# Cross-attention and 4-bit FFN on eight cores: GpSimd weighs part of the early weights, the softmax reciprocals are widened by 0/1 products, x1 is remade at the end, the half tile uses two array parts, and the start has a new order

## What was changed

Six things change together. For tiles 0 to 5 DVE weighs only the gate and up columns, and GpSimd the down columns, in two instructions; for tiles 0 to 2 DVE weighs gate and up apart. The denominators of softmax(q) are gathered as a 64x128 array and spread by products with a 0/1 matrix, in place of two copies and eight turns for each sequence. The copy of x1 from PSUM on ACT goes; x1 is worked out from the normalised rows near the end. The half tile becomes the last but one, and its `down` uses rows 0 to 63 of the array for one sequence and 64 to 127 for the other. TensorE gets products whose results nobody reads (`keep_warm`), 20 at the start, and 8 and 4 ahead of `gate_up(0)`. The order of transfers, of DVE, of ACT and of TensorE at the start is new.

```diff
+    REST = FULL - 1
...
+    def shared(k):
+        return k <= 5
+    def parts(k):
+        if shared(k):
+            return [(0, GU), (GU, 2 * GU)] if k <= 2 else [(0, 2 * GU)]
+        return pieces(k)
+    def weighed(k, i=None):
+        return sum(len(parts(j)) for j in range(k)) + (len(parts(k)) if i is None else i + 1)
...
+        gather = sb("gather", [P, HT * (HALF + HEADS)])
+        spread = sb("spread", [HALF, HT, P])
+        rden = [sb(f"rden{b}", [HALF, P]) for b in range(B)]
...
+                    sp.wait_ge(w_ready, weighed(k - SCALE_SLOTS))
+                    if shared(k - SCALE_SLOTS):
+                        sp.wait_ge(down_ready, k - SCALE_SLOTS + 1)
...
+            load_x(0)
+            load_piece(0)
+            load_ctx(0)
+            load_x(1)
+            load_ctx(1)
             fetch_scales(0)
-            load_codes(0)
+            load_piece(1)
+            load_piece(2)
+            load_codes(1)
             copy_scales(0)
             fetch_scales(1)
-            load_codes(1)
+            load_codes(2)
             copy_scales(1)
             fetch_scales(2)
-            load_codes(2)
+            load_codes(3)
...
+            def weigh_down(k):
+                pool.wait_ge(bend7_done, count(k))
+                v = w[k % SLOTS][:, 2 * GU:COLS]
+                nc.gpsimd.tensor_scalar(v, v, OFFSET, None, ALU.add).then_inc(down_shifted, 1)
+                pool.wait_ge(down_shifted, k + 1)
+                pool.wait_ge(scale_in[k % SCALE_SLOTS], 16 * (EACH - 1) * (k // SCALE_SLOTS + 1))
+                nc.gpsimd.tensor_tensor(v, v, scale[k % SCALE_SLOTS][:, 2 * GU:COLS], ALU.mult).then_inc(down_ready, 1)
             for i in range(2):
                 for b in range(B):
                     inverse_root(i, b)
+            for k in range(TILES):
+                if shared(k):
+                    weigh_down(k)
...
-            def copy_x1(b):
+            def x1_again(b):
+                act.wait_ge(x2_turned, 2 * B)
+                act.wait_ge(std_ready, b + 1)
                 act.wait_ge(x2a_ready, b + 1)
-                nc.scalar.copy(x1[b][:, :], pair[b]).then_inc(x1_copied, 1)
+                act.wait_ge(x2b_ready, b + 1)
+                nc.scalar.activation(x2[b][:, :], x2[b][:, :], ACT.Identity, bias=mv[1][b][:, 0:1], scale=std[b][:, :]).then_inc(x1_ready, 1)
...
+            bend1(0, 0)
             exp_q(0)
+            exp_k(0)
             copy_ctxT(0)
-            exp_k(0)
+            copy_expkT(0)
             exp_q(1)
-            bend1(0, 0)
+            copy_ctxT(1)
+            bend1(0, 1)
+            bend1(0, 2)
             exp_k(1)
-            copy_expkT(0)
-            bend1(0, 1)
-            copy_ctxT(1)
-            widen_b(0)
-            bend1(0, 2)
             bend6(0, 0)
-            widen_b(1)
             bend7(0, 0)
+            bend1(1)
             copy_expkT(1)
+            power2(1)
+            normalise_b(0)
             bend6(0, 1)
-            bend1(1)
-            power2(1)
             bend6(0, 2)
-            bend7(0, 1)
-            bend7(0, 2)
-            copy_x1(0)
-            normalise_b(0)
             bend1(2)
+            bend6(1)
             normalise_b(1)
             copy_xTa(0)
             copy_xTa(1)
-            bend6(1)
+            bend7(0, 1)
+            bend7(0, 2)
             bend7(1)
-            copy_x1(1)
             bend1(3)
             power2(3)
+            bend6(2)
             silu_gate(0)
-            bend6(2)
             bend7(2)
             bend1(4)
+            silu_gate(1)
             bend6(3)
-            silu_gate(1)
             bend7(3)
             bend1(5)
             power2(5)
...
+            for b in range(B):
+                x1_again(b)
...
-                a, b = pieces(k)[i]
-                dve.wait_ge(bend7_done, count(k, i))
+                a, b = parts(k)[i]
+                dve.wait_ge(bend7_done, count(k, min(i, len(pieces(k)) - 1)))
                 dve.wait_ge(scale_in[k % SCALE_SLOTS], 16 * (EACH - 1) * (k // SCALE_SLOTS + 1))
-                nc.vector.scalar_tensor_tensor(wt(k, i), wt(k, i), OFFSET, scale[k % SCALE_SLOTS][:, a:b], ALU.add, ALU.mult).then_inc(w_ready, 1)
+                v = w[k % SLOTS][:, a:b]
+                nc.vector.scalar_tensor_tensor(v, v, OFFSET, scale[k % SCALE_SLOTS][:, a:b], ALU.add, ALU.mult).then_inc(w_ready, 1)
...
+                    dve.wait_ge(half_ready, 3)
+                    v = inter[k % 2][0:HALF, 0:C]
+                    nc.vector.tensor_tensor(v, silu[k % 2][0:HALF, 0:C], v, ALU.mult).then_inc(half_gated, 1)
+                    nc.vector.tensor_tensor(inter[k % 2][HALF:P, C:T], silu[k % 2][HALF:P, C:T], pGU[k % 2][HALF:P, 0, C:T],
+                                            ALU.mult).then_inc(inter_ready, 1)
...
             stats(0, 0)
             shift(0, 0)
             max_k(0)
+            power2(0, 0)
+            log3(0, 0)
             stats(0, 1)
-            rsum_k(0)
+            rden_q(0)
             shift(0, 1)
             max_k(1)
-            rden_q(0)
-            power2(0, 0)
-            log3(0, 0)
             power4(0, 0)
             log5(0, 0)
-            rden_q(1)
-            rsum_k(1)
+            soft_q(0)
             power2(0, 1)
             log3(0, 1)
+            power2(0, 2)
             power4(0, 1)
-            power2(0, 2)
-            soft_q(0)
             log5(0, 1)
+            rden_q(1)
+            rsum_k(0)
+            mask_kv(0)
             log3(0, 2)
-            mask_kv(0)
-            weigh(0, 0)
+            power4(0, 2)
+            log5(0, 2)
+            stats(1, 0)
+            rsum_k(1)
             soft_q(1)
-            stats(1, 0)
-            power4(0, 2)
             shift(1, 0)
-            log5(0, 2)
+            normalise_a(0)
             mask_kv(1)
-            normalise_a(0)
             log3(1)
             power4(1)
+            log5(1)
             stats(1, 1)
-            log5(1)
+            copy_xTb(0)
             shift(1, 1)
             normalise_a(1)
-            copy_xTb(0)
+            weigh(0, 0)
+            copy_xTb(1)
             power2(2)
             weigh(0, 1)
-            copy_xTb(1)
-            weigh(0, 2)
             log3(2)
+            weigh(1, 0)
             power4(2)
-            weigh(1)
             log5(2)
+            weigh(1, 1)
             log3(3)
             power4(3)
             gated(0)
             log5(3)
-            weigh(2)
+            weigh(2, 0)
+            weigh(2, 1)
             power2(4)
             log3(4)
+            gated(1)
             power4(4)
-            gated(1)
+            log5(4)
             weigh(3)
-            log5(4)
             for k in range(4, TILES):
...
-                pe.wait_ge(masks_ready, 1)
+                pe.wait_ge(gather_ready, 1)
                 for t in range(HT):
-                    i = pe.matmul(pDen[b][:, t * HEADS:(t + 1) * HEADS], expq[b][:, t * P:(t + 1) * P], headsel[:, :],
-                                  start=True, stop=True)
+                    i = pe.matmul(pDen[b], gather[:, t * HALF:(t + 1) * HALF], expq[b][:, t * P:(t + 1) * P],
+                                  start=(t == 0), stop=(t == HT - 1))
                 i.then_inc(den_done, 1)
-            def turn_rden(b):
-                pe.wait_ge(rdenwa_ready, b + 1)
+            def spread_rden(b):
+                pe.wait_ge(rden_ready, b + 1)
+                pe.wait_ge(spread_ready, 1)
                 if b:
                     pe.wait_ge(softq_ready, 1)
                 else:
                     pe.wait_ge(ctxT_ready, 1)
-                turn(pRdenT[b], rdenw[b], range(HT // 2))
-                pe.wait_ge(rdenwb_ready, b + 1)
-                turn(pRdenT[b], rdenw[b], range(HT // 2, HT)).then_inc(rden_turned, 1)
+                for t in range(HT):
+                    i = pe.matmul(pRden[b][:, t * P:(t + 1) * P], spread[:, t, :], rden[b][:, :], start=True, stop=True)
+                i.then_inc(rden_spread, 1)
...
+            def keep_warm(place, n):
+                for _ in range(n):
+                    pe.matmul(place[:, 0:P], ident[:, :], ident[:, :], start=True, stop=True)
             pe.wait_ge(ident_ready, 1)
+            keep_warm(pair[3], 20)
             turn_ctx(0)
             denominators(0)
             turn_expk(0)
+            turn_ctx(1)
+            spread_rden(0)
+            k_times_v(0)
             denominators(1)
-            turn_ctx(1)
-            k_times_v(0)
+            put_x(0)
             turn_expk(1)
-            turn_rden(0)
-            put_x(0)
-            turn_rden(1)
             attend(0)
+            spread_rden(1)
             k_times_v(1)
+            turn_x2(0)
             put_x(1)
             attend(1)
-            turn_x2(0)
+            pe.wait_ge(kvs_ready, 2)
+            keep_warm(pair[3], 8)
             turn_x2(1)
+            pe.wait_ge(xTa_ready, 1)
+            pe.wait_ge(xTb_ready, 1)
```

(160 more changed lines are left out.)

3 lines of the change are left out of this document (removed).

## The computation

```python
x = x + xattn(layernorm(x), ctx, ctx)      # softmax(q) over 16 channels of a head, softmax(k) over 1024 columns
x = x + ffn(layernorm(x))                  # output

def ffn(x):                                # H = 1024, I = 2752, weights as 4-bit codes and block scales
    Wg = dequant_nf4(gate_codes, gate_scales)      # NF4[code] * scale, one scale for 64 inputs
    Wu = dequant_nf4(up_codes, up_scales)
    Wd = dequant_nf4(down_codes, down_scales)
    inter = silu(x @ Wg.T) * (x @ Wu.T)
    return inter @ Wd.T
```

## Where the time went without the edit

| what | value |
|---|---|
| device time, median of 3 runs | 279.95 us (279.83 to 280.66) |
| profiled execution: its time / span of its slowest core | 280.24 us / 278.5 us |
| spans of the eight cores | 276.2 to 278.5 us |
| busy: PE / DVE / ACT / POOL | 92% / 83% / 82% / 2% |
| chain that ended last, by engine | PE 81%, ACT 7%, DVE 4%, issue 3%, DMA 3% |
| 10 to 20 us: DVE / ACT busy | 7.55 / 7.43 us of 10 |
| 40 to 50 us: PE / DVE / ACT busy, granted clock | 4.17 / 9.49 / 8.09 us of 10, 0.57 |
| 70 to 100 us: PE / DVE / ACT busy, DMA share | 30.00 / 29.70 / 29.87 us of 30, 0.98 |

### Profiler output for the unedited kernel

One profiled execution on the slowest core, in us unless ns is written; L12 is line 12 of the kernel. 1 busy time (PEld: TensorE's weight loads), 2 busy tenths in 40 slices (PEclk: granted clock), 3 DMA queues, 4 the chain that ended last, 5 costly groups with the idle time before them and its releaser, 6 DMA issues.

```text
span 278.5 us, 2646 instructions; the slowest of 8 cores (276.2 to 278.5 us)
## 1 busy us (share of the span) xinstructions
PE 256.9 (92%) x1008; PEld 190.3 (68%) x1008; DVE 230.6 (83%) x171; ACT 229.4 (82%) x127; POOL 6.1 (2%) x18
## 2 busy tenths in 40 slices
PE   0799944998999999999999999999999999999995
PEld 0798523885776776776786786786786686686662
DVE  1685999997999999999999999899899899743003
ACT  2568997999999999999999999989989989841010
POOL 2100111000000000000000000000000000000000
PEclk9999995799999999999999999999999999999998
DMA  7999999997999999999999899799344342000004
GB/s 156 287 367 365 364 328 298 318 321 272 348 360 309 381 394 330 304 345 377 371 320 341 327 337 335 251 406 351 125 176 171 113 153 113 0 0 2 0 0 151
DMA packets 9196, 71.48 MB, mean 257 GB/s; under 512 B 2272, under 2 KB 2272, under 8 KB 3680
## 3 DMA queue, kind: packets, MB, share of 16 engines
q1 hardware_dynamic: 8896, 70.79, 72.4%
q10 hardware_dynamic: 288, 0.52, 0.5%
HBM read 44.70 MB, written 1.05 MB: 164 GB/s over the span
## 4 chain that ended last, share of the span: by engine, by line
PE 81%; ACT 7%; DVE 4%; issue 3%; DMA 3%; POOLq 1%; POOL 0%; SPq 0%; DVEq 0%
PE pair L668 48%; PE pair L679 26%; PE pair L571 3%; DMA cs<-in_ctx 3%; PE pair L588 2%; ACT w L323 2%; ACT w L316 2%; DVE w L479 2%; PE pair L607 1%; ACT w L309 1%; ACT w L302 1%; POOLq L71 1%; ACT L333 0%; DVE bn L407 0%; DVE expq L437 0%
## 5 line engine op out<-in xcount | busy, mean ns | idle before, releaser
L668 PE MATMUL pair<-xT,w 128*128 128x256 f32 x688 | 154.0, 383 | 2.9 <-issue 2.0
L668 PEld LDWEIGHTS pair<-xT,w 128*128 128x128 f32 x688 | 132.0, 192 | 30.3 <-issue 13.1
L679 PE MATMUL pair<-w,inter 128*128 128x512 f32 (+1 forms) x176 | 79.1, 593 | 0.0
L479 DVE SCALAR_TENSOR_TENSOR w<-w,scale 128x3072 f32<-128x3072 f32 (+2 forms) x24 | 73.0, 3042 | 2.6 <-ACT w L323 2.6
L316 ACT ACTIVATE w<-w 128x3072 f32<-128x3072 int32 (+2 forms) x24 | 60.2, 2509 | 1.3 <-DVE w L473 1.3
L323 ACT ACTIVATE w<-w 128x3072 f32<-128x3072 f32 (+2 forms) x24 | 60.3, 2517 | 0.6
L302 ACT ACTIVATE w<-w 128x3072 f32<-128x3072 int32 (+2 forms) x24 | 60.1, 2504 | 0.4 <-DMA w<-in_codes 0.4
L679 PEld LDWEIGHTS pair<-w,inter 128*128 128x128 f32 (+1 forms) x176 | 33.4, 190 | 33.4 <-issue 32.3
L461 DVE TENSOR_SCALAR w<-w 128x3072 f32<-128x3072 f32 (+2 forms) x24 | 38.5, 1603 | 1.4 <-ACT w L309 1.0
L473 DVE TENSOR_SCALAR w<-w 128x3072 f32<-128x3072 f32 (+2 forms) x24 | 38.5, 1603 | 0.6
L467 DVE TENSOR_SCALAR w<-w 128x3072 int32<-128x3072 int32 (+2 forms) x24 | 38.4, 1599 | 0.2
(11 more groups left out here) (50 smaller groups left out, 79.0 us busy)
## 6 DMA issues: line engine op xcount, KB each, us to landing
w<-in_codes SPq DMA_DIRECT2D x20, 1536.0 KB, 9.1
scale<-scale SPq DMA_DIRECT2D x63, 384.0 KB, 4.9
scale<-in_scales SPq DMA_DIRECT2D x42, 192.0 KB, 5.7
w<-in_codes SPq DMA_DIRECT2D x3, 512.0 KB, 11.7
xs<-in_x SPq DMA_DIRECT2D x2, 512.0 KB, 6.7
cs<-in_ctx SPq DMA_DIRECT2D x2, 512.0 KB, 9.0
w<-in_half_codes SPq DMA_DIRECT2D x1, 1024.0 KB, 7.5
scale<-scale SPq DMA_DIRECT2D x3, 256.0 KB, 2.4
```

The costliest lines, as they stand in the source:

```text
L479: nc.vector.scalar_tensor_tensor(wt(k, i), wt(k, i), OFFSET, scale[k % SCALE_SLOTS][:, a:b], ALU.add, ALU.mult).then_inc(w_ready, 1)
L668: i = pe.matmul(pGU[k % 2][:, g, :], w[k % SLOTS][:, a:a + P], xT[:, t, :], start=(t == 0), stop=(t == HT - 1))
L679: i = pe.matmul(pX1[m][h], inter[k % 2][0:rows, m * C:(m + 1) * C], w[k % SLOTS][0:rows, a + h * WIDE:a + (h + 1) * WIDE], start=(k == 0), ...
```

## Measured

The kernel now needs 2.4% more time.

| | before | after |
|---|---|---|
| device time, median | 279.95 us | 286.29 us |
| ratio to before (95% interval) | 1 | 1.0243 (1.0182 to 1.0303) |
| profiled execution: time / span of its slowest core | 280.24 / 278.5 us | 286.29 / 284.5 us |
| DVE busy | 230.6 us | 243.2 us |
| TensorE idle ahead of gate_up, waiting for a weigh | 0.9 us | 10.3 us |

The kernel is slower: 6.3 us by the medians, where 274.4 us had been forecast. In some executions part of the cores ran at a granted clock near 0.89 or lower and took some 25 us longer (in all 13 of the kernel in which DVE weighs all columns, in 1 of the changed kernel's 5), so I give the times of the other executions and, where I say so, the spans of the cores at full clock (0.96 and more): 275.3 to 279.7 us for before, 282.1 to 287.0 us for the changed kernel.

A forecast was written before the change was run, and what follows sets the result against it. The prediction took TensorE as the bound from about 68 us on. It summed 279.95 - 1.7 (half tile) - 4.5 (start) + 0.7 (stalls) to about 274.4 us, range 270.5 to 278.5.

The forecast's parts named there:

- The bound: From about 68 us on TensorE limits the kernel, 6.91 us of gate and up a tile, with no gap.
- The half tile: At the half tile's down, two row parts running side by side save half of 3.5 us: -1.7 us.
- The start: Before tile 2: gate_up(0) 3 to 4 us earlier, plus half of 2.1 us at tiles 0 and 1; -4.5 us.
- The allowance for GpSimd: At tiles 3 to 6, GpSimd's two passes take from DVE about what they spare it; +0.7 us for stalls.
- The way to a slower kernel: GpSimd, starved or blocking DVE, delays down(0) to down(5) and scale slots 1.5 us a tile; about 282 us, chance 0.07.

## Looking back

### Why the prediction was wrong

The cause of the measured loss is that GpSimd and DVE don't work side by side here: GpSimd's two passes over 1024 columns held DVE's instructions up, in the stretch where DVE was already full. DVE's busy time went from 230.6 to 243.2 us, although DVE was spared a third of the weigh of six tiles. With DVE weighing all columns, and everything else of the change in place, DVE's busy time was 230.3 us and the cores at full clock (a granted clock of 0.96 and more) needed 269.7 to 274.6 us, where the changed kernel's needed 282.1 to 287.0 and before's 275.3 to 279.7. That gain over before is one of these cores: in each of that kernel's 13 executions others were at a clock near 0.89, and its device time was 298 to 305 us. With the same two passes made on an array that no other engine reads or waits for, DVE was busy for 248.9 us and they needed 287.8 to 292.9. And the kernel before with GpSimd's part alone took 289.56 us in place of 280.52.

Point by point:

- **The bound.** The prediction had TensorE as the bound from about 68 us on, with a stream that has no gap. That holds for before. In the changed kernel TensorE still waits 3.04 us for a weigh ahead of tile 3 and 0.81 us ahead of tile 5, and its stream has no gap only from 106.6 us on.
- **The half tile.** Forecast was 1.7 us less, by its down running in two row parts at once. Measured: 1.92 us in place of about 3.5, that is 1.6 less. Right.
- **The start.** The prediction put gate_up(0) 3 to 4 us earlier; it came 5.5 us earlier (42.28 against 47.77 us). The prediction's whole term for the start was 4.5 us. What it is worth is seen with DVE weighing all columns, by the medians of the cores at full clock: tile 2 starts 5.6 us earlier (61.0 against 66.6), tile 3, which then waits for its own weigh, 3.9 (73.1 against 77.0), and the cores end 5.4 us earlier, of which 1.6 are the half tile's. So the term was about right in the end, a little large. Its mechanisms were there: eight turns at 10.17 us took 1.10 us in place of 1.94, the granted clock of 40 to 50 us was 1.00 in place of 0.57, and the second root took 0.55 us in place of 1.99. Not in the prediction was that the new order of transfers brings the context 2.0 us later (medians 9.7 and 7.7 us).
- **The allowance for GpSimd: the step that failed.** The prediction wrote that, if waiting holds both ways, GpSimd's passes "take from DVE about what they spare it. I allow +0.7 us for stalls at tiles 3 to 6". The mechanism was named rightly, from a root of one column that took 1.99 us beside a DVE instruction. The size was wrong, and it had not been worked out. Six tiles were spared about 6.6 us (six times 1.1). DVE's busy time still rose by 12.6, so the passes took about 19 us from it, or 3.2 us a tile; with the passes on the unused array, 3.1. With one pass, the product, left in, DVE's busy time was 236.4 us, so the product takes about 2.1 us a tile, twice what is spared, and the addition the other 1.1.
- **What the stall costs.** DVE had 63.6 of 66 us of work in 44 to 110 us before. There was no room for 3.2 us a tile, so the loss came through almost whole: gate_up(0) started 5.5 us earlier than before, tile 5 7.3 us later (106.58 against 99.29 us). These 12.8 us are about what DVE's busy time rose by.
- **The way to a slower kernel** that the prediction gave, GpSimd starved by DVE or holding it up, at 282 us, was in part the one that came about, at 286.3 us. A slower kernel had been given a chance of 0.07. That was too low for a term whose only evidence was one small row. What the prediction had this lead to, down and the scale slots coming late, was not what cost the time: TensorE never waits for GpSimd's results in the trace. The transfer queue did wait for them (14.5 us in four waits), but no weigh is seen to wait for its scales.

The Trainium skill, "SBUF — State Buffer", section "Who interferes with whom", says that a DVE instruction in a 2-port mode, or one with two inputs in SBUF beside a GpSimd instruction that reads SBUF, contends with GpSimd for shared ports: whichever starts first has them for all of its instruction, and the other "fully blocks". For the product this case's trace agrees: the DVE instruction recorded at 77.20 us ended 1.6 us after the product's end at 79.37, and took 3.78 us in place of 1.75. By that rule each pass that meets DVE's work costs DVE about the pass's own time. The product's 2.1 us a tile agree, as its own time is about 2.2 us (77.16, when DVE's instruction before it ended, to 79.37). The addition's 1.1 us a tile are less than the about 1.8 us of its own time (an estimate from the trace: its 3.54 us from 72.01 on, less the 1.75 us of work of the DVE instruction that ended meanwhile).

### What to carry to other kernels

Before giving a part of a full DVE's elementwise work to GpSimd, price GpSimd's own time as time taken from DVE, not as free time beside it, wherever DVE runs f32 TENSOR_SCALARs or two-input instructions from SBUF, as here. Here 1.1 us a tile was spared for about 3.2 us taken. When several changes go in together and the kernel is slower, take out first the one that loads an engine that is already full: here it hid a gain of about 5 us in the spans of the cores.

### What the runs showed of the hardware

- Each of GpSimd's six products held one instruction of DVE by 2.0 to 2.2 us, TENSOR_SCALAR or weigh. Over 1024 columns the two-input weigh took 3.37 us beside one, where 1.22 us is usual. The two rows are the gate part of tile 1, in the changed kernel and in the kernel with DVE weighing all columns (core 3).

```profile
48.01 3.37 DVE L533 SCALAR_TENSOR_TENSOR w<-w,scale 128x1024 f32<-128x1024 f32 x1
```
```profile
45.05 1.22 DVE L533 SCALAR_TENSOR_TENSOR w<-w,scale 128x1024 f32<-128x1024 f32 x1
```

- GpSimd's addition (TENSOR_SCALAR) did not hold DVE for its whole length. It is recorded from 72.01 us, before DVE's instruction at 72.14; that one took 2.52 us, only 0.77 more than alone, and ended at 74.66, ahead of the addition's end at 75.55. DVE's next one, from 74.91, took 0.5 us more than alone. The product did hold DVE to its end. The Trainium skill's "SBUF — State Buffer", section "Who interferes with whom", has the first to start keep the ports for its whole instruction; the product agrees with that, and the addition, whose records here are ahead of DVE's by 0.13 us, doesn't.
- TensorE's half pace at its first work doesn't show in the granted clock. Before, the eight turns at 8.98 and at 19.00 us took 1.94 and 1.95 us with a granted clock of 1.00 for 10 to 20 us; the same turns took 1.04 to 1.10 us later or behind the warming products.
- A stall of TensorE was paid for again behind it. After a wait of 4.58 us, eight products of gate_up took 6.76 us, about twice their usual 3.45, and the granted clock of 60 to 70 us was 0.70.

```profile
59.75 6.76 PE L740 MATMUL pair<-xT,w 128*128 128x256 f32 x16 [4.58 <-DVE w L533]
```

- Products with 64 rows in two row parts of the array took 1.92 us for eight records, a little over half of the about 3.5 that they took one after the other.
